# A second attention that stays on the chip, and expert stages in another order of products

## What was changed

The systems no longer go through DRAM: scaled key products and values are laid out in slots and put onto partitions by VectorE's 32 x 32 transposes, in 128 lanes. The offsets `time_maa_*` are added by TensorE from a transposed copy (`maa_t`). The clip of the decays, their application and the masks are placed between steps of the elimination, and so are ScalarE's SiLU and its tables. The solution is transposed on VectorE, and the output is 48 small products. In an expert stage the order becomes up 0, 1, 2, down 0, up 3, down 1, 2, 3, and a pair's products are ordered by the shape of their tiles. `HELD` goes from 4 to 8.

```diff
-UP_BANKS, HELD = 4, 4
+UP_BANKS, HELD = 4, 8
...
+                    o = [bank[(2 * p + a) % UP_BANKS][:, 0:2 * UPW].rearrange("p (u f j) -> p u f j", u=2, f=FCH)
+                         for a in range(2)]
                     for u in range(2):
-                        t = slice(32 * u, 32 * u + 32)
-                        o = [bank[(2 * p + a) % UP_BANKS][:, UPW * u:UPW * (u + 1)].rearrange("p (f j) -> p f j", f=FCH)
-                             for a in range(2)]
                         for a in range(2):
                             for j in range(4):
-                                mm(o[a][32 * j:32 * j + 32], xm[:, t], w[:, a, :, j], start=True, stop=False)
+                                mm(o[a][32 * j:32 * j + 32, u], xm[:, 32 * u:32 * u + 32], w[:, a, :, j],
+                                   start=u == 0, stop=False)
+                    for u in range(2):
                         for j in range(4):
                             for a in range(2):
                                 rows = slice(64 * a, 64 * a + D1)
-                                last = mm(o[a][32 * j:32 * j + 32], xr[rows, t], w[rows, 2, :, j], start=False, stop=True)
+                                last = mm(o[a][32 * j:32 * j + 32, u], xr[rows, 32 * u:32 * u + 32], w[rows, 2, :, j],
...
                 up(0)
                 logits()
                 up(1)
+                up(2)
+                if l:
+                    gate_rows()
                 down(0)
-                for p in range(2, EP):
-                    up(p)
-                    if l and p == 2:
-                        gate_rows()
-                    down(p - 1)
+                up(3)
+                down(1)
+                down(2)
                 if l == 0:
                     pe.wait_ge(S["ld_b"], 32)
                     nc.tensor.transpose(bank[5][:, 0:NEXP * FCH], b1_rows[:], c("ident", NEXP * FCH)[:, 0:NEXP * FCH])\
                         .then_inc(S["b1_tr"], 1)
+                    pe.wait_ge(S["ld_att1"], 16)
+                    at = ATT1["maa"][0]
+                    for i in range(4):
+                        last = mm(bank[5][32 * i:32 * i + 32, 64:64 + HC], att1[0:HC, at:at + 32], c("ident", HC)[:, 0:HC],
+                                  start=True, stop=True)
+                    last.then_inc(S["maa_tr"], 1)
                 down(EP - 1)
...
+                def low_mix(bk, lo, hi):
+                    for i, (w, ready) in enumerate(((maa_w1, "own_ready"), (maa_w1x, "diff_ready"))):
+                        pe.wait_ge(S[ready], 1)
+                        for ch in range(2):
+                            last = mm(bk[0:hi - lo, 0:TOK], w[:, ch, lo:hi], xd[:, i, ch, :],
...
+                def offsets(bk, m):
+                    rows = rows_of(m)
                     for ch in range(2):
-                        for i, w in enumerate((maa_w1, maa_w1x)):
-                            last = mm(bk[0:hi - lo, 0:TOK], w[:, ch, lo:hi], xd[:, i, ch, :],
-                                      start=ch + i == 0, stop=ch + i == 2)
-                    last.then_inc(S["a1_mt"], 1)
-                def mixed(i, m):
-                    alone = m == MIX_ALONE
-                    p = 0 if alone else 32 * MIX_REST.index(m)
+                        at = rows.start + 6 * ch + 1 + m
+                        mm(bk[0:HC, ch * TOK:(ch + 1) * TOK], maa_t[rows, :],
+                           c("ident")[rows, at:at + 1].broadcast_to([32, TOK]), start=ch == 0, stop=False)
...
-                for i in range(2):
-                    for g in range(GROUPS):
-                        rows = slice(32 * g, 32 * g + 32)
-                        for hh in range(2):
-                            for n in range(PAIRS):
-                                p, t = 64 * hh + 32 * n, 32 * n + T * i
-                                out = psum[p:p + 32, GRAM_BANKS, 0:2 * T][:, g]
-                                last = mm(out.rearrange("p (a k) -> p a k", a=2), kti[rows, i, hh, 32 * n:32 * n + 32],
-                                          knx[rows, :, hh, t:t + T], start=i == 0, stop=i == 1)
+                pe.wait_ge(S["mt_ready"], 2)
+                mixed(bank[7], 2)
+                mixed(bank[6], 0)
+                pe.wait_ge(S["kn_ready"], 1)
+                for g in range(GROUPS):
+                    rows = slice(32 * g, 32 * g + 32)
+                    for hh in range(2):
+                        for n in range(PAIRS):
+                            p, t = 64 * hh + 32 * n, slice(32 * n, 32 * n + 32)
+                            for a in range(2):
+                                last = mm(bank[GRAM_FIRST + g][p:p + 32, APART * a:APART * a + 32], knx[rows, a, hh, t],
+                                          knx[rows, a, hh, t], start=True, stop=True)
                 last.then_inc(S["a1_gram"], 1)
-                pe.wait_ge(S["per_key_ready"], 1)
-                mm(bank[7][:, 0:HH * T], c("image"), per_key.rearrange("p h k -> p (h k)"), start=True, stop=True)\
-                    .then_inc(S["a1_per_key"], 1)
-                mixed(2, MIX_LATE[0])
+                halves(bank[0], own, 2, True, False)
                 pe.wait_ge(S["xdx_ready"], 2)
-                halves(bank[0], xc[:, 2], 2, False, True).then_inc(S["a1_v"], 1)
+                halves(bank[0], chosen(2), 2, False, True).then_inc(S["a1_v"], 1)
+                pe.wait_ge(S["gs_ready"], 1)
...
-                pe.wait_ge(S["solved"], 1)
-                nc.tensor.transpose(bank[4][:, 0:SYSP], xsol.rearrange("p t k -> p (t k)"), c("ident", SYSP)[:, 0:SYSP])\
-                    .then_inc(S["a1_xt"], 1)
-                keep_warm(WARM["placed"], bank[2])
-                for i, to_image in enumerate(("to_even", "to_odd")):
-                    pe.wait_ge(S["vals_ready"], i + 1)
-                    last = mm(bank[3][:, 0:RH * SYSP // 2], c(to_image), vals[:, i].rearrange("p m s k -> p (m s k)"),
-                              start=i == 0, stop=i == 1)
-                last.then_inc(S["place_mm"], 1)
-                pe.wait_ge(S["amix_ready"], 1)
-                transpose_keys(amix, bank[7], bank[6]).then_inc(S["a1_at"], 1)
...
+                pe.wait_ge(S["xt_ready"], 1)
+                solution = xt1.rearrange("p c (b i h) -> p b c i h", b=2, i=2)
+                for h in range(HH):
+                    for i in range(2):
+                        for q4 in range(4):
+                            p = slice(32 * q4, 32 * q4 + 32)
+                            last = mm(bank[1][p, HD * h:HD * (h + 1)].rearrange("p (b c) -> p b c", b=2),
+                                      amt[p, h, i, :], solution[p, :, :, i, h], start=i == 0, stop=i == 1)
+                last.then_inc(S["a1_y"], 1)
...
                     act.wait_ge(S["b1_tr"], 1)
+                    act.wait_ge(S["maa_tr"], 1)
                     f(first_b[:].rearrange("p a e f -> p (a e f)"), bank[5][:, 0:NEXP * FCH], ACT.Copy)\
                         .then_inc(S["first_b_ready"], 1)
+                    f(maa_t[:], bank[5][:, 64:64 + HC], ACT.Copy).then_inc(S["maa_turned"], 1)
...
+                act.wait_ge(S["sys_in"], 1)
+                f(sysm[:, 0:T, 0:T], laid[:, 0:T, :], ACT.Exp).then_inc(S["sys_exp"], 1)
...
+                for k in range(4, T - 1):
+                    move_row(k)
+                    if k == 8:
+                        preload(ACT.Silu)
+                        act.wait_ge(S["a1_g"], 1)
+                        f(sg, bank[0][:, 0:HC], ACT.Silu).then_inc(S["g_ready"], 1)
+                        preload(ACT.Sqrt)
+                    if k == 12:
+                        act.wait_ge(S["a1_gbt"], 1)
+                        f(flat(gbt), bank[0][0:HC, 0:128], ACT.Copy).then_inc(S["gbt_ready"], 1)
...
+                    v.tensor_scalar(maa_w1x[:, ch], maa_w1[:, ch], maa[:, ch, 0:1], None, ALU.mult)
                 wv = w4[:, :, 2].rearrange("p c (h k) -> p c h k", k=HD)
                 mean = v_mean[:].rearrange("p (c h) -> p c h", c=2)
                 link(v.tensor_reduce(mean, wv, AX.X, ALU.add))
                 v.scalar_tensor_tensor(wv, bc(mean, 3, HD), -1.0 / HD, wv, ALU.mult, ALU.add).then_inc(S["folded"], 1)
...
+                v.tensor_tensor(gs[:, 0:T].rearrange("p j (i h) -> p j i h", i=2)[:, :, :, 0:HH],
+                                heads_apart(GRAM_FIRST, 0, 32).rearrange("p h (i j) -> p j i h", i=2),
+                                bc(query, 1, T), ALU.mult).then_inc(S["gs_ready"], 1)
+                dve.wait_ge(S["gs_ready"], 1)
+                link(v.transpose(lanes.rearrange("p j (b x) -> p j b x", b=2), bc(gs[:], 2, 2)))
+                link(v.tensor_tensor(laid, lanes[:, :, 0:T], lanes[:, :, T:32], ALU.add))
+                body = laid[:, 0:T]
+                link(v.tensor_tensor(body, body, bc(laid[:, T], 2, T), ALU.mult))
+                v.tensor_scalar(body, body, -20.0, 20.0, ALU.max, ALU.min).then_inc(S["sys_in"], 1)
+                dve.wait_ge(S["v_ready"], 1)
```

(142 more changed lines are left out.)

205 lines of the change are left out of this document (80 added, 125 removed).

## What the kernel has to compute

```python
# second attention: 16 tokens an image, 12 heads of 16 channels
dxprev = 0.5 * (left + right) - x
m = jnp.tanh((x + dxprev * time_maa_x) @ maa_w1).reshape(Bb, Tt, 5, DMIX)
mw, mk, mv, mr, mg = jnp.einsum('btcd,cde->cbte', m, maa_w2)
xw, xk, ... = x + dxprev * (time_maa_w + mw), x + dxprev * (time_maa_k + mk), ...
r, k, v, g = xr @ Wr, xk @ Wk, xv @ Wv, jax.nn.silu(xg @ Wg)
cs = jnp.cumsum(-jnp.exp(heads(time_decay + jnp.tanh(xw @ decay_w1) @ decay_w2)), axis=2)
A = A_fwd + A_bwd            # lower and upper triangle of decayed r k products, exponents clipped to 60
P = jnp.eye(Tt) + jnp.exp(jnp.clip(temp * gram, -20.0, 20.0))     # gram of the normalised keys
Pv = jnp.linalg.solve(P, v_h)
y = jnp.einsum('bhts,bhsk->bhtk', A, Pv)    # then group norm, times g, @ Wo
# an expert stage (top 2 of 8, silu without biases in the first, gelu with them in the second)
h = gelu(jnp.einsum('bsd,edh->bseh', x, w1) + b1)
y = jnp.einsum('bseh,ehd->bsed', h, w2) + b2
out = jnp.einsum('bse,bsed->bsd', expert_w, y)
```

## The kernel as it stood

| | us |
|---|---|
| median of 3 runs (lowest, highest) | 137.63 (136.69, 138.5) |
| profiled execution: its time | 137.21 |
| its span, slowest core (7) | 135.4 |
| spans of the 8 cores | 131.9 to 135.4 |
| busy: TensorE / VectorE / ScalarE | 108.9 / 59.8 / 50.7 |
| first expert stage, up and down products of core 7 | 28.98 to 48.7 |
| `h2` written (second attention may begin) | 52.3 |
| elimination | 78.7 to 96.5 |
| `h3` written (second expert stage may begin) | 106.4 |
| last row of the chain begins | 132.62 |

### Profiler output for the unedited kernel

The page is one execution under the profiler, slowest core; times in us unless marked ns, Lnnn a source line. Parts: engine busy times, 40 slices in busy tenths (PEclk is TensorE's granted clock), DMA queues, the critical chain, the costliest instruction groups (busy, mean ns, idle before and its releaser), DMA issues.

```text
span 135.4 us, 3553 instructions; the slowest of 8 cores (131.9 to 135.4 us)
## 1 busy us (share of the span) xinstructions
PE 108.9 (80%) x1491; PEld 83.9 (62%) x1491; DVE 59.8 (44%) x278; ACT 50.7 (37%) x142; POOL 6.2 (5%) x16
## 2 busy tenths in 40 slices
PE   7389998999999987999999720049599998989460
PEld 7268886865655766888998510049366755566330
DVE  2603456145621634203420479999823348043121
ACT  3104416162201597507101211112912447764910
POOL 2000000021000000000030100000100201000000
PEclk9955999999999999655555555558999999999997
DMA  3699999999999999999995100000000000000000
GB/s 100 154 253 305 363 345 332 340 351 324 331 336 333 338 340 316 356 354 354 329 305 215 33 20 0 2 5 0 0 0 0 5 0 5 0 5 0 2 0 15
DMA packets 3927, 23.24 MB, mean 172 GB/s; under 512 B 500, under 2 KB 1122, under 8 KB 1736
## 3 DMA queue, kind: packets, MB, share of 16 engines
q1 hardware_dynamic: 3432, 22.27, 49.6%
q10 hardware_dynamic: 368, 0.46, 1.1%
q0 software_dynamic: 112, 0.30, 0.7%
HBM read 22.83 MB, written 0.20 MB: 170 GB/s over the span
## 4 chain that ended last, share of the span: by engine, by line
PE 56%; DVE 15%; DMA 13%; ACT 9%; issue 4%; SPq 1%; POOLq 0%
PE psum L353 11%; PE psum L535 9%; PE psum L514 8%; DMA p_scratch<-second_l 6%; DVE second_l L1201 6%; DMA second_l<-tok_w 6%; PE psum L518 5%; DVE second_l L1205 5%; ACT hid L802 4%; PE psum L603 2%; PE psum L594 2%; DMA second_l<-p_scratch 2%; PE psum L424 2%; PE psum L372 2%; DVE second_l L1225 1%
## 5 line engine op out<-in xcount | busy, mean ns | idle before, releaser
L353 PE MATMUL psum<-idle 128*64 128x128 bf16 x319 | 27.2, 251 | 11.1 <-DVE second_l L1201 11.1
L353 PEld LDWEIGHTS psum<-idle 128*64 128x64 bf16 x319 | 24.3, 131 | 13.3 <-DVE second_l L1201 11.4
L535 PE MATMUL psum<-second_l,hid 128*64 128x192 f32 x192 | 17.4, 330 | 2.7 <-ACT hid L802 2.2
L535 PEld LDWEIGHTS psum<-second_l,hid 128*64 128x64 f32 x192 | 13.7, 137 | 5.7 <-issue 4.7
L740 ACT ACT_TABLE_LOAD x12 | 15.4, 1283 | 2.5 <-issue 2.4
L1050 DVE STREAM_TRANSPOSE turned<-psum 128x384 f32<-128x384 f32 x16 | 8.4, 559 | 15.6 <-PE psum L518 15.5
L802 ACT ACTIVATE hid<-turned,first_b 128x64 f32<-128x64 f32 x48 | 11.9, 335 | 6.8 <-DVE turned L1050 4.8
L514 PE MATMUL psum<-first_l,xm 128*32 128x192 f32 x256 | 13.7, 332 | 0.0
L1201 DVE TENSOR_TENSOR second_l<-second_l 96x60 f32<-96x60 f32 (+13 forms) x61 | 11.6, 212 | 0.0
L514 PEld LDWEIGHTS psum<-first_l,xm 128*32 128x32 f32 x256 | 6.8, 109 | 4.7 <-issue 3.6
L862 ACT ACTIVATE second_l<-second_l 96x23 f32<-96x23 f32 (+14 forms) x15 | 3.3, 217 | 15.2 <-DVE second_l L1201 12.9
(11 more groups left out here) (230 smaller groups left out, 132.3 us busy)
## 6 DMA issues: line engine op xcount, KB each, us to landing
first_l<-w_l SPq DMA_DIRECT2D x8, 1152.0 KB, 29.5
second_l<-w_l SPq DMA_DIRECT2D x8, 1152.0 KB, 29.1
att<-att_pack SPq DMA_DIRECT2D x1, 1478.0 KB, 33.8
second_l<-tok_w SPq DMA_DIRECT2D x2, 288.0 KB, 6.3
second_l<-att_pack SPq DMA_DIRECT2D x1, 439.5 KB
late<-late_consts SPq DMA_DIRECT2D x1, 368.0 KB, 14.5
second_l<-x_pack SPq DMA_DIRECT2D x1, 198.0 KB, 3.2
row<-rows ACTq DMA_DIRECT2D x1, 192.0 KB, 6.8
```

The lines of the kernel that those rows point to most:

```text
L353: mm(bk[0:64, 384:512], idle[:, 0:64], idle[:], start=True, stop=True)
L535: last = mm(bank[6 + p % 2][64 * a:64 * a + TOK, 0:D], hid[:, (2 * p + a) % HELD, f, :], w[:, a, f, :], start=f == 0, stop=f == FCH - 1)
```

## A guess before measuring

On core 7, the slowest, the second attention's serial chain and the second expert stage's wait for its last GELU set the time; -9 -1 -3 +2 +2 -4.5 +0.5, plus a little for grouped products, takes 137.6 to 123.5 us (119 to 128).

## On the chip

Change in run time: -4.7%.

The changed kernel takes 131.39 us (median of 4 runs, 129.8 to 131.9) against 137.62 us; the ratio is 0.9531, with a 95% interval of 0.9406 to 0.9655. It is 6.2 us faster, where 123.5 us and no more than 128 were forecast. Medians are over all runs of a kernel, while ratios leave out executions in which a whole die ran at a lower clock, so where many were such (all three edits together: median 129.41 us, ratio 0.9054) the ratio is to be read. Its profiled execution took 131.56 us, with a span of 129.6 us on core 2, the slowest (124.1 to 129.6 us over the eight cores). Core 2 had begun its first expert stage only at 33.7 us, the others at 26.9 to 31.5 us; the change leaves what stands ahead of that stage alone, but for GpSimd's zero fills.

The account below looks back on a forecast made before the run.

Parts of the forecast that it names:

- The DRAM trip: Second attention, key products to first pivot: 14.3 us through DRAM become some 5 us of VectorE steps, saving 9 us.
- The GELUs: Second expert stage: third pair's up products first, GELUs almost back to back, 12 us instead of 16.75, saving 4.5 us.
- The elimination: Second attention's elimination: decays and masks moved in cost 2 us, ScalarE's two table loads between rows 8 and 9 about 2 us.
- Behind the elimination: From solution to heads' outputs: one VectorE transpose replaces two TensorE passes, 4.9 us become about 1.8, saving 3 us.
- The first expert stage: First expert stage gains nothing; waiting for attention weights, it ends 0.5 us later on core 7, more on others.
- Mixing: Second attention, ahead of the DRAM trip: shorter mixing saves about 1 us.

## Review

### Why the prediction was wrong

The direction was right, and so were two mechanisms; the size was not: 6.2 us were gained and 14 forecast. The main cause of the gain is that the 16 x 16 systems no longer travel through DRAM: from the key products to the first pivot the cores need 3.9 us in the median where they needed 16.6. The second is the order of the second expert stage, where first to last GELU takes 12.7 us instead of 16.7. As wholes the two halves of the change are worth about the same, since most of what the DRAM trip gives is paid back inside the attention: with the new order of the experts alone the lowest time was 133.25 us where the kernel before had 137.16 beside it, and with the new attention alone the ratio was 0.9711 (0.9589 to 0.9833), 4.0 us. What was forecast and did not come was given back in four places: the first expert stage, the mixing, the elimination and the stretch behind it. An edit was made for each but the mixing (no wait for the attention weights, rows 0 to 4 copied first, 30 idle products instead of 64), and the three in one kernel brought the ratio to the kernel before from 0.9531 to 0.9054, on 137.62 us from 131.2 to 124.6 us, 6.6 us.

**The DRAM trip: undersized.** The trip of the systems through DRAM, 14.3 us, was to become a chain of VectorE steps of 5 us (-9); measured is -12.7. The 14.3 us were those of core 7, where the load took 2.38 us. On core 1 of the same profile the load took 6.44 us, and the median core needed 16.6 us. The new chain was oversized as well: a 32 x 32 transpose of 544 columns takes 0.75 us, the four steps around it 0.29 to 0.44 us each, and with the transpose of the values and the last two mixes it is 3.9 us in all.

**The GELUs: right.** With the third pair's up products ahead of the first down products, ScalarE was to run its GELUs almost back to back. Forecast -4.5 us, measured -4.0. The only gap left is 0.77 us after the first pair.

**The elimination: the step that failed most plainly.** The forecast was +2 us for decays and masks placed between its steps and +2 us for ScalarE's two table loads; measured is 24.8 us instead of 17.8, +7.0. The table loads are there with 1.78 us. A second wait of 2.28 us had been put at nothing: ScalarE runs its instructions in program order, and its copy of row 1 stood behind the copy of the queries and the decay's exponential, whose products TensorE delivers at 74.9 and 75.8 us, while VectorE wants the row at 73.9 us. With rows 0 to 4 copied first, the wait is gone, the elimination takes 22.6 us and the kernel 128.33 us. The rest, 3 us, is work: clip 0.41, application 0.42 and 0.68, two masks of 0.37 and the transpose of 0.64 us, which the forecast had counted with the stretch behind.

The Trainium skill, page "ScalarE activation tables: per-element evaluation and per-set limits", section "What a function is on this engine", states that two functions in different sets are one table load of 1283 ns apart. The trace agrees: the twelve loads took 1283 ns on average, and the two between the copies of rows 8 and 9 are 2.57 of the 3.3 us between these copies.

**Behind the elimination: a gain lost.** One transpose on VectorE instead of two passes through TensorE was to bring the solution to the output 3 us sooner; measured is -1.3 (3.7 instead of 5.0 us). The output products themselves are short, 1.0 us. But the 64 products on idle data ahead of them start only when ScalarE has copied the gate's transpose behind row 12, and end at 99.3 us where the solution is there at 96.3. That they had moved behind such a wait can be read in the diff and was not. With 30 of them the stretch is 1.8 us and the kernel takes 128.79 us.

**The first expert stage: right cause, too small.** The last down products and ScalarE's table loads were to wait for the attention weights and cost 0.5 us on the slowest core, "more on others"; measured is +2.4 in the median. The attention weights land at 47 to 48.6 us, and the last down products, formerly free of them, now come after. On four cores TensorE waits for them, for up to 2.4 us, and on two of these it then goes to its lower clock (on core 0 the granted clock is 1.00 from 48 to 49 us and 0.50 from 50 to 51 us), where the products take 3.0 and 3.4 us instead of 2.1. With the wait taken out, the stage is 1.8 us shorter and the kernel takes 127.95 us. The order of the experts adds perhaps 0.7 us, no more than the stretch varies by from one execution to another: on some cores TensorE now asks for the fourth pair's weights before they have landed (41.3 us on one). The new order does save 0.3 us a pair in the up products (2.25 us instead of 2.54), and this stage cannot use it on the cores where it waits for weights afterwards.

**Mixing: wrong sign.** From `h2` to the scaled key products the attention was to be 1 us shorter; measured is +1.9 (10.2 instead of 8.3 us), although two steps were removed. Two things lengthen it. The first is ScalarE's program order once more. On TensorE the second group of low-rank mixing products now stands behind the key products, but on ScalarE the tanh of that group and a table load still stand ahead of squaring the keys. ScalarE of core 3, before and then changed (tanh L823 and L843, squares L828 and L846):

```profile
55.09 0.23 ACT L823 ACTIVATE second_l<-psum 128x64 f32<-128x64 f32 x1 [0.82 <-PE psum L586]
55.34 1.28 ACT L740 ACT_TABLE_LOAD   x1
58.29 0.27 ACT L828 ACTIVATE second_l<-psum 96x128 f32<-96x128 f32 x1 [1.46 <-PE psum L603]
```

```profile
58.46 0.22 ACT L843 ACTIVATE second_l<-psum 128x64 f32<-128x64 f32 x1 [3.03 <-PE psum L598]
58.70 1.28 ACT L758 ACT_TABLE_LOAD   x1
60.11 0.26 ACT L846 ACTIVATE second_l<-psum 96x128 f32<-96x128 f32 x1
```

Before, the keys were squared 0.1 us after their products had ended (58.19 us); changed, the products end at 57.53 us and the squares begin 2.6 us later. From `h2` to the end of the key products the core needs 4.1 us instead of 6.1, so the 2 us saved there are more than given back. TensorE stands still for L846 on every core, for 1.15 to 1.50 us.

The second is the clock. The stage on core 0, before and then changed (TensorE's busy time is the first number behind the length, its granted clock the number ahead of the last two):

```profile
50.81:59.07 8.26, 8.12 (x139) 7.23 (x140) 3.15 (x12) 4.87 (x13) 0.00 (x0) 1.00 0.99 329
```

```profile
54.43:64.82 10.39, 9.24 (x140) 8.32 (x139) 2.00 (x9) 4.83 (x11) 0.00 (x0) 0.75 1.02 334
```

Before, six of eight cores went through the mixing at full clock, in 8.2 to 8.4 us, and the two others in 12.1 and 12.2 us. In the changed kernel every core falls to the lower clock somewhere in it, and needs 9.1 to 11.3 us. The change also takes out idle products that filled TensorE's waits in this stretch (24 of them, `mt`, `xdx` and `knx`), which the description of the change leaves out. Which wait or which missing filler starts the fall is not settled: the stretch is 9.3 to 9.4 us with the wait for the weights removed, but also with the rows copied first, an edit that comes later in the program. No run puts the tanh behind the squares or the idle products back. An estimate from the core that kept the full clock longest (core 3, mean 0.90, 9.12 us against 8.27 before): some 0.8 of the 1.9 us are there even so, and the rest goes with the clock.

The forecast was worked out on core 7, one of the two at the lower clock before. There the mixing became shorter, 10.0 instead of 12.1 us, and mixing and DRAM trip together 13.9 instead of 26.4 us, where the forecast took 10 us off the two.

In sum, against the forecast: +1.9 first stage, +2.9 mixing, -3.7 DRAM, +3.0 elimination, +1.7 behind it, +0.5 GELUs, and 1.6 us by which the first expert stage began later in this execution, where nothing was changed. That is 7.9 us, as much as lies between 123.5 and 131.4. The agreement is partly luck: the stretches are medians over cores and the time is that of the slowest, and two short stretches that the forecast did not name became 0.2 and 0.3 us shorter.

### What to carry to other kernels

When work is moved from a wait into a busy loop, write down every engine's program order inside that loop: an engine off the critical path that serves the loop (here one row copy a step) must have nothing ahead of the copy that waits for a third engine. The same holds wherever one engine's order is changed and the order of the engine that serves it is left: the tanh ahead of the squared keys was the same mistake outside the loop. Idle products that hold the clock belong to a point in time, and a change that shortens what is ahead of them, or puts a new wait before them, can turn them into the longest item. A stage that ends with the landing of its weights had nothing to gain here from faster products, and lost when the next stage's preparation was put ahead of its last ones.

### What the runs showed of the hardware

The DRAM trip is long and uneven for 144 KB: 8.35 us out on core 7 and 8.13 on core 1, and 2.38 against 6.44 us back.

The lower clock lengthens what follows, on some cores and not on others of the same execution: with 30 idle products in the elimination instead of 64, the 30 behind the attention's output, of 128 columns each, took 1.68 us on core 0 (granted clock 1.00) and 2.88 us on core 6 (0.50 from 99 to 101 us), 56 and 96 ns each. In the changed kernel two cores waited 2.36 us for the same weights; on one the granted clock then fell to 0.50, on the other it stayed at 1.00. The Trainium skill, page "TensorE: Matmul & The Clock Gate", section "Wait — 56ns, not 53.3ns?", gives 106 to 107 ns from start to start at 1.2 GHz and 55 to 56 ns at 2.4 GHz for this width. The first core agrees; on the second the mean lies between the two levels.
